# Cross-attention with online softmax: the difference of row maxima on another engine, the running sums' update and a piece's comparison at other steps

### What is the reference?

```python
# layer: x (2,256,512) -> cross attention over ctx (2,4096,512) -> second attention -> ternary FFN
q = rmsnorm((hidden @ Wq + bq) by 16 heads of 128) * qn_w
k = rmsnorm((ctx @ Wk + bk) by 4 heads) * kn_w;  v = ctx @ Wv + bv      # each k, v head serves 4 q heads
scores = einsum('bhsd,bhed->bhse', q, k) / sqrt(128) + mask
out = einsum('bhse,bhed->bhsd', softmax(scores, axis=-1), v) @ Wo       # softmax over 4096 keys
# ternary_quant of the FFN weights, for groups of 64, bf16 (no input of it depends on x):
scale = clip(mean(abs(w)), 1e-8); w_hat = clip(round(w / scale), -1, 1) * scale
```

### What was edited?

The difference A is computed by Pool and no more by VectorE. B, which stood behind step 7 of the unit before (and, for unit 0, in the head of the part), stands behind step 2 of its own unit. The comparison Qe stands 8 steps behind its piece's begin, was 7.

```diff
--- before.py
+++ after.py
@@ -117,7 +117,7 @@
     order = []
 
 
-    ternary_lag = {"Qb": 3, "Qc": 5, "Qd": 6, "Qe": 7, "Qf": 8, "Qg": 11}
+    ternary_lag = {"Qb": 3, "Qc": 5, "Qd": 6, "Qe": 8, "Qf": 8, "Qg": 11}
     ternary_begin = {p * STEPS + 13 * j // 4 - 3: p * PART_PIECES + j
                      for p in range(PARTS - 1) for j in range(STEP_PIECES)}
 
@@ -135,9 +135,9 @@
 
     output_weights = [6, 7, 10, 11, 14, 15, 18, 19, 24, 25, 28, 29, 40, 41, 44, 45]
     late_first = ("C6 K5 X4 S0 V4 C7 S8 K6 X5 S1 V5 S9 K7 X6 S2 V6 S3 X7 V7 S4 E0 S5 E1 S6 E2 S7 E3 S10 S11 S12 T0 H0 "
-                  "A0 S13 T1 H1 B0")
+                  "A0 S13 T1 H1")
     late = ("C6 K5 Qb0 X4 S0 V4 Qc0 Qd0 C7 S8 K6 Qe0 Qf0 Qb1 X5 S1 V5 Qc1 Qd1 S9 K7 Qe1 Qf1 X6 S2 V6 S3 X7 V7 Qg0 S4 "
-            "E0 S5 E1 S6 E2 S7 E3 S10 S11 S12 T0 H0 A0 S13 T1 H1 B0 Qg1")
+            "E0 S5 E1 S6 E2 S7 E3 S10 S11 S12 T0 H0 A0 S13 T1 H1 Qg1")
 
     def add(part, text):
         for word in text.split():
@@ -177,8 +177,8 @@
                 order.append(("J", part, u - 1))
             if e == 6 and u + 1 < UNITS:
                 order.append(("A", part, u + 1))
-            if e == 7 and u + 1 < UNITS:
-                order.append(("B", part, u + 1))
+            if e == 2:
+                order.append(("B", part, u))
             ternary(part * STEPS + n)
             if not last:
                 add(part + 1, early.get(n, ""))
@@ -970,13 +970,6 @@
                         in1=mask_sb[:, u % QT, c * BANK:(c + 1) * BANK], scale=-1.0,
                         scalar=before[:, u, r:r + 1], op0=ALU.add, op1=ALU.min,
                         accum_out=after[:, u, r:r + 1]).then_inc(scored, 1)
-                elif what == "A":
-                    unit = part * UNITS + i
-                    dve.wait_ge(scored, part * SCORES + scores_of_unit(i))
-                    if unit >= 2:
-                        dve.wait_ge(alpha_done, unit - 1)
-                    nc.vector.tensor_tensor(diff[:, unit % 2, :], max_new[:, i, :], max_old[:, i, :], ALU.subtract)\
-                      .then_inc(diff_done, 1)
                 elif what == "H":
                     n = part * STEPS + i
                     dve.wait_ge(pT_hi_done, n + 1)
@@ -1119,6 +1112,13 @@
                         pool.wait_ge(kT_ps, tile)
                     nc.gpsimd.tensor_tensor(heads(kn[:, :]), heads(kb[:, :]), over_heads(rs[:, :]), ALU.mult)\
                       .then_inc(kn_done, 1)
+                elif what == "A":
+                    unit = part * UNITS + i
+                    pool.wait_ge(scored, part * SCORES + scores_of_unit(i))
+                    if unit >= 2:
+                        pool.wait_ge(alpha_done, unit - 1)
+                    nc.gpsimd.tensor_tensor(diff[:, unit % 2, :], max_new[:, i, :], max_old[:, i, :], ALU.subtract)\
+                      .then_inc(diff_done, 1)
                 elif what == "B":
                     unit = part * UNITS + i
                     pool.wait_ge(alpha_done, unit + 1)
```

### What did one profiled run look like?

The page is one execution under the profiler, slowest core; times in us unless marked ns, Lnnn a source line. Parts: engine busy times, 40 slices in busy tenths (PEclk is TensorE's granted clock), DMA queues, the critical chain, the costliest instruction groups (busy, mean ns, idle before and its releaser), DMA issues. The chain is left out here.

```text
span 899.3 us, 14754 instructions; the slowest of 8 cores (892.3 to 899.3 us)
## 1 busy us (share of the span) xinstructions
PE 849.2 (94%) x4902; PEld 675.6 (75%) x4926; DVE 617.0 (69%) x1456; ACT 492.1 (55%) x1016; POOL 416.4 (46%) x478
## 2 busy tenths in 40 slices
PE   7989999999999999989999999899999999999897
PEld 6767777777787777777877777778777778777785
DVE  4765688888656788786577888865778777752433
ACT  3454288777342787764427877743365566621411
POOL 2447138885446289874461988843610010010012
PEclk9989999999999999999999999999999999999989
DMA  8615023233110233222012232231112221220720
GB/s 228 217 59 209 15 88 100 91 98 92 63 47 30 77 92 103 77 88 101 24 53 76 77 108 87 65 112 36 42 53 71 71 71 48 70 96 1 233 97 7
DMA packets 42203, 75.83 MB, mean 84 GB/s; under 512 B 4560, under 2 KB 16848, under 8 KB 41104
## 3 DMA queue, kind: packets, MB, share of 16 engines
q1 hardware_dynamic: 42128, 74.89, 26.8%
HBM read 64.26 MB, written 10.62 MB: 83 GB/s over the span
## 5 line engine op out<-in xcount | busy, mean ns | idle before, releaser
L616 PE MATMUL x_ps_s<-x_kT_hi,x_q 128*128 128x512 f32 x512 | 213.5, 421 | 14.6 <-DVE x_max_new L968 12.0
L983 DVE TENSOR_TENSOR x_pT_lo<-x_ps_pT,x_pT_hi 128x512 fp32r<-128x512 f32 x256 | 175.8, 688 | 66.1 <-ACT x_pT_hi L806 64.4
L806 ACT CAST x_pT_hi<-x_ps_pT 128x512 fp32r<-128x512 f32 x256 | 149.2, 584 | 122.0 <-PE x_ps_oT L641 114.5
L629 PE MATMUL x_ps_pT<-all_ident,all_p 128*128 128x128 f32 x1024 | 154.1, 273 | 4.3 <-DVE x_pT_lo L983 4.3
L629 PEld LDWEIGHTS x_ps_pT<-all_ident,all_p 128*128 128x128 f32 x1024 | 126.2, 141 | 40.5 <-DVE x_pT_lo L983 9.8
L791 ACT ACTIVATE all_p<-all_p,x_max_new 128x1024 f32<-128x1024 f32 x128 | 147.4, 1152 | 5.7 <-DVE x_max_new L968 5.7
L616 PEld LDWEIGHTS x_ps_s<-x_kT_hi,x_q 128*128 128x128 f32 x512 | 96.6, 189 | 42.9 <-DVE x_max_new L968 11.0
L641 PE MATMUL x_ps_oT<-x_pT_hi,x_v_hi 128*128 128x512 f32 x256 | 121.7, 476 | 2.3 <-ACT x_oT L812 2.3
L968 DVE CUSTOM_DVE_ANT_0 all_p<-x_ps_s,all_mask,x_max_mid 128x512 f32<-128x512 f32 x128 | 94.6, 743 | 15.8 <-PE x_ps_s L616 15.8
L641 PE MATMUL x_ps_oT<-x_pT_lo,x_v_hi 128*128 128x512 f32 x256 | 101.1, 395 | 0.0
L641 PE MATMUL x_ps_oT<-x_pT_hi,x_v_lo 128*128 128x512 f32 x256 | 100.9, 394 | 0.0
(11 more groups left out here) (224 smaller groups left out, 1735.7 us busy)
## 6 DMA issues: line engine op xcount, KB each, us to landing
x_q<-q_dram SPq DMA_DIRECT2D x30, 512.0 KB, 3.9
all_tw<-in_ffn_w SPq DMA_DIRECT2D x48, 256.0 KB, 2.9
x_c_in<-in_context SPq DMA_DIRECT2D x32, 256.0 KB, 3.3
ternary_dram<-x_tr SPq DMA_DIRECT2D x48, 128.0 KB, 2.9
all_p<-in_Wq SPq DMA_DIRECT2D x4, 1024.0 KB, 13.1
q_dram<-x_q SPq DMA_DIRECT2D x8, 512.0 KB, 3.1
all_mask<-in_mask SPq DMA_DIRECT2D x8, 512.0 KB, 6.2
x_c_in<-in_Wo SPq DMA_DIRECT2D x8, 512.0 KB, 3.6
```

The lines of the kernel that those rows point to most:

```text
L616: last = nc.tensor.matmul(ps_s[n % 2][:, :], q[:, unit % 2, a, r * P:(r + 1) * P], b[:, u // QT, c * BANK:(c + 1) * BANK], start=(k == 0), ...
L629: last = nc.tensor.transpose(ps_pT[n % 2][:, r * P:(r + 1) * P], p[:, u % 2, r, e * P:(e + 1) * P], ident[:, :])
L806: nc.scalar.copy(pT_hi[:, n % 2, :], ps_pT[n % 2][:, :]).then_inc(pT_hi_done, 1)
L983: nc.vector.tensor_tensor(pT_lo[:, n % 2, :], ps_pT[n % 2][:, :], f32(pT_hi[:, n % 2, :]), ALU.subtract).then_inc(pT_lo_done, 1)
```

### What were the times without the change?

| | us |
|---|---|
| median of 3 runs | 901.31 (900.35 to 902.54) |
| the profiled execution's own time | 901.38 |
| its span on the slowest core (core 2) | 899.3 (all cores 892.3 to 899.3) |
| TensorE busy | 849.2 (94%) |
| VectorE busy | 617.0 (69%) |
| ScalarE busy | 492.1 (55%) |
| Pool (GpSimd) busy | 416.4 (46%) |

### What did the forecast say?

TensorE was taken as the limit where the change acts. From 901.3 us, 1.5 us gained by the moved difference and 5 us lost to ScalarE's stalls were summed to about 904.5; predicted was 904.0 us, between 897.5 and 911.0.

### Faster or slower?

The edit cost 2.5% of the run time.

The changed kernel takes 924.83 us (923.66 to 925.25, 4 runs) against 901.47 us of the kernel before on the same chip: 23.4 us between the two medians. The ratio of the runs is given as 1.0247, with a 95% interval of 1.0226 to 1.0269, which is 20.4 to 24.2 us. The profiled execution's span is 923.5 us on its slowest core (core 5), and 915.0 us on its fastest, so every core is slower. The clock isn't in it: TensorE was granted 0.990 on that core, as on core 2 before.

What follows compares the result with a forecast made beforehand.

Steps and rivals of the forecast that it cites:

- TensorE is the limit: Where the change acts: TensorE bounds, its score products waiting 12.0 us for running maxima, its transposes 4.3 us for low parts.
- 20 stalls of 1.5 us on ScalarE: Before ScalarE's absolute value, waiting for Pool's add-back two pieces earlier: 1.5 us each, in about half of 42 pieces.
- 0.2 to 0.3 us of each stall reach TensorE: Through ScalarE's casts for the next transposes: this much of each of 20 stalls passes on, costing 4 to 6 us.
- about a step less 1 us: Estimated slack of ScalarE's casts before a stall reaches TensorE; a step is 1.91 us.
- The difference off VectorE gives 1 to 2 us: Moving the difference of maxima to Pool frees 10.8 us of VectorE, of which 1 to 2 us was in TensorE's way.
- The sums' update merely moves: On ScalarE, the update has slack at both places, so its 0.21 and 0.18 us per unit only change place.
- The other side: Full Pool gets the comparison hardly later, ScalarE sees nothing, freed VectorE gives about 898.5 us; faster by over 0.2%: 0.33.

### Why the prediction had the cause and missed the size

The kernel became 23.4 us slower (901.47 to 924.83) because a comparison on VectorE was put one step later. It releases Pool's add-back, and that frees one of two buffers which ScalarE fills with the absolute values of the piece two later. ScalarE works in its order, so while it stands for that buffer, the exponentials, the casts and the copies that TensorE needs stand behind it. This is shown from four sides: the comparison's move alone gave 925.43 us; the rest of the change without it gave 900.91 us; with the late comparison kept but the absolute value one step later too, so that the old distance was restored, the kernel took 906.05 us; and with the old comparison and the absolute value one step *earlier* it took 922.87 us. The kernel before took 901.10 us beside these four. The forecast was 904.0 us, between 897.5 and 911.0.

- **TensorE is the limit, and others' losses count only as they reach it.** Held: its busy time hardly moved (849.2 to 853.1 us, the second with 24 more matmul records in the trace). Of the two waits that the prediction named as the way in, the one for the low parts grew from 4.3 to 17.5 us and the one for the running maxima fell from 12.0 to 9.3 us. A third, not named, for ScalarE's copy of the output sums, grew from 2.3 to 9.1 us.
- **20 stalls of 1.5 us on ScalarE.** Held: 21 waits before the absolute values, 29.9 us, so 1.42 us each; 4 waits and 1.6 us before the change. One pair of rows, an add that ended 0.41 us ahead of its waiter against a step of 1.91 us, was enough to see a stall. That half of the pieces have one was said without a count. In the order, six pieces of a part begin only 6 steps after the piece two before, and each stalled; the seventh stall of each part is at a distance of 7 steps, where Pool had fallen behind, and that wasn't foreseen.
- **0.2 to 0.3 us of each stall reach TensorE, 4 to 6 us in all.** This is the step that failed. In the changed kernel's second part, seven stalls were followed by TensorE waits of 7.1 us in all, 1.0 us a stall; the three parts are alike, so that is 21 us. Two things were wrong. First, the sign stands right behind the absolute value and waits for Pool's next operation on its own buffer. The prediction left this out: these waits went from 5 (2.2 us) to 24 (9.8 us), 0.41 us each, so a stall is 1.85 us and not 1.5. Second, the slack was stated and then not used: "about a step less 1 us" is 0.9 us, and 1.5 less 0.9 is 0.6 us a stall, so 12 us for 20 stalls, where the prediction wrote 4 to 6. Measured, the slack was smaller too: in five of the seven, stall less TensorE's wait is 0.4 to 0.6 us, as from 1.38 and 0.44 us on ScalarE to 1.21 on TensorE, with an exponential of 1.13 us between sign and cast. The prediction's last sum is off besides: 901.3 - 1.5 + 5 is 904.8, not 904.5.
- **The difference off VectorE gives 1 to 2 us.** Not found. It freed 10.8 us of VectorE for some 6.5 us of Pool (32 times 0.202), and the difference and the sums' update moved without the comparison gave a ratio of 0.9995 (0.9977 to 1.0013). In that run's trace TensorE's waits for the running maxima and the low parts are 11.3 and 3.3 us, where they had been 12.0 and 4.3, but the wait for the copy of the output sums is 3.0 and had been 2.3. The rest of why nothing came of it is open.
- **The sums' update merely moves.** Nothing speaks against it: the same run holds it, and it was not tried alone.
- **The other side: Pool is so full that the comparison comes no later for it.** It didn't happen. In the kernel before, Pool stood for the comparison in 18 of the 48 pieces (22.5 us) and came later than it in the others. With the comparison a step later it stood in 42 (56.8 us), so Pool was late by less than a step in most pieces, and the add-back did come later. VectorE's idle time before its low parts grew from 64.4 to 103.7 us instead of shrinking.

Open is the rest of 5 us (1.0031 to 1.007) that stayed with comparison and absolute value both one step later. Pool still stood 41.5 us for the comparison in it, and ScalarE's work lay at other steps; which of them costs was not tried. One thing in its trace, and in the changed kernel's, the prediction had no term for: once in each of three parts Pool comes so late to a piece's subtraction that VectorE stands 2.9 us before the comparison, and TensorE 1.6 us for the running maxima behind it (1.6 and 0.5 us in the kernel before). Nor was it tried what the sign costs apart from the absolute value, as both moved together in every run.

### What carries over to other kernels?

When an operation in a fixed order is moved later, look for who waits for the buffer that it frees, one or two rounds of that buffer on, and compare the gap in the trace with the size of the move: here 0.41 us against a step of 1.91 us. Price a stall on an engine that feeds the limiting one by the whole run of waits that stand together, plus what lies in its queue ahead of the needed instruction, less the slack, and carry that subtraction out. Count the stalls from the order, by the distance between the freeing and the refilling operation, and look what else is ordered behind each engine that now comes late: here the copy of the output sums on ScalarE and the running maxima on VectorE. A small operation taken off an engine that isn't the limit may be worth nothing, however long it looks in the table.

### What did the runs show of the hardware?

The difference of maxima, 128 partitions by 4 elements, took 147 ns at its shortest and 153 in the median on VectorE, but 1146 at its longest. The timeline of the kernel before shows what a long one meets:

```profile
394.76 1.16 POOL L1173 TENSOR_TENSOR x_tr<-x_tdelta,x_tkeep 128x512 bf16<-128x512 bf16 x1
394.81 1.13 DVE L978 TENSOR_TENSOR x_diff<-x_max_new,x_max_old 128x4 f32<-128x4 f32 x1
```

It starts 0.05 us behind a Pool operation and ends with it, at 395.94 against 395.92. The Trainium skill, "SBUF — State Buffer", section "Who interferes with whom", says that a VectorE instruction with two inputs in SBUF contends with a GpSimd instruction that reads SBUF; by that rule, whichever starts first holds the shared ports until it is done, and this row agrees. So do all 15 of the 32 differences that took 252 to 1146 ns: each started while such an operation of Pool, 128 by 512 in bf16, was under way and ended 0.02 us behind it. Three rows don't agree, one of them here (other instructions left out):

```profile
413.69 1.01 POOL L1116 TENSOR_TENSOR x_rs<-x_var,all_neghalf 128x4 f32<-128x4 f32 x1
414.39 0.15 DVE L978 TENSOR_TENSOR x_diff<-x_max_new,x_max_old 128x4 f32<-128x4 f32 x1
```

Pool's power of 128 by 4 elements also reads two tiles and lasts 1.01 us, but the difference in the midst of it took 0.15 us. So in this trace a long Pool instruction didn't always hold VectorE until its end. On Pool the same difference took 191 to 218 ns in the changed kernel. All 32 took 10.8 us, where 32 of the median would be 4.9. With the difference on Pool and the sums' update moved, and nothing else, the ratio was 0.9995 (0.9977 to 1.0013), so to be rid of these 5.9 us on VectorE brought nothing that shows.
